# Pairwise field products on one core: whole units of sums for one engine each, and another order of gathers and folds

### Which function is being tuned?

```python
e = jnp.stack([tbl_0[ids[:, 0]], ..., tbl_31[ids[:, 31]]], axis=1)      # (512, 32, 64)
rows, cols = np.triu_indices(32, k=1)                                   # 496 pairs
pij = jnp.einsum('bpe,dpe,bpd->bp', e[:, rows, :], kernel, e[:, cols, :])
z = pij @ W.T + b                                                       # (512, 256)
h = jnp.concatenate([z, dense_ctx], axis=1)                             # (512, 272)
h = jnp.maximum(h @ W_top1 + b_top1, 0.0)                               # (512, 512)
h = jnp.maximum(h @ W_top2 + b_top2, 0.0)                               # (512, 256)
y = h @ W_top3                                                          # (512, 1)
```

### Which lines change?

- The sums of a unit are no longer split. `share_sums` goes through the units with a running balance, in which VectorE pays 1 for a pair and 2 for an instruction and ScalarE 3.3 for a pair, and gives each unit whole to the engine that would have less. Only the very last unit is split, two thirds to VectorE.
- GpSimd folds 0, 1, 5 and 17 units in the four tiles, 23 in all, where it folded 6 in each, 24 in all.
- All 32 gathers of the second tile follow those of the first at once. Those of the third come as one block ahead of the second tile's one fold, and wait for the products of the first tile. Of the fourth, 8 come ahead of the folds of the third tile and 5 behind each.
- VectorE clears `pij`, and ScalarE its accumulators `act_ps`, between tiles, since the units of one buffer are now another engine's in the next tile.
- At the end, the four matmuls of the dense context are issued ahead of the last transposes and not behind them.

```diff
--- before.py
+++ after.py
@@ -58,28 +58,61 @@
     return next(u for u, unit in enumerate(UNITS_OF) if unit[0] == m)
 
 
-ACT_SHARE = 0.535
-POOL_UNITS = (14, 18, 21, 27, 31, 35)
+
+POOL_UNITS = ((), (35,), (11, 17, 23, 29, 35), (3, 5, 7, 9, 11, 14, 15, 17, 20, 21, 23, 25, 27, 29, 31, 33, 35))
 POOL_LEVELS = (32, 16, 8)
 POOL_LAG = 5
-EARLY_GATHERS = 14
-assert all(not UNITS_OF[u][3] for u in POOL_UNITS)
-
-
-def dve_fields(u):
-
-    if u in POOL_UNITS:
-        return UNITS_OF[u][2]
-    own = [0 if v in POOL_UNITS else UNITS_OF[v][2] for v in range(u + 1)]
-    share = round(sum(own) * (1 - ACT_SHARE)) - round(sum(own[:u]) * (1 - ACT_SHARE))
-    return min(max(1, share), UNITS_OF[u][2])
-
-
-def act_pairs(u):
-    m, i0, n, extra = UNITS_OF[u]
-    if u in POOL_UNITS:
+
+EARLY_GATHERS, GATHERS_EACH = (32, 32, 8, 0), (0, 0, 5, 0)
+assert sum(a + b * len(c) for a, b, c in zip(EARLY_GATHERS, GATHERS_EACH, POOL_UNITS)) >= (TILES - 1) * FIELDS
+assert all(not UNITS_OF[u][3] for units in POOL_UNITS for u in units)
+
+
+def pooled(g):
+
+    return g >= 0 and g % UNITS in POOL_UNITS[g // UNITS]
+
+
+
+
+PAIR_WEIGHT, STEP_WEIGHT, ACT_WEIGHT = 1.0, 2.0, 3.3
+
+
+def share_sums():
+
+    fields = []
+    for tile in range(TILES):
+        dve = act = 0.0
+        for u, (m, i0, n, extra) in enumerate(UNITS_OF):
+            pairs = 2 * n * PAIR_WEIGHT
+            dve += STEP_WEIGHT + pairs + 2 * extra
+            act += ACT_WEIGHT * extra
+            if pooled(tile * UNITS + u):
+                fields.append(n)
+                dve += STEP_WEIGHT + pairs * POOL_LEVELS[-1] / DIM
+            elif tile * UNITS + u == TOTAL - 1:
+                fields.append(2 * n // 3)
+            elif act + ACT_WEIGHT * pairs <= dve + STEP_WEIGHT + pairs:
+                fields.append(0)
+                act += ACT_WEIGHT * pairs
+            else:
+                fields.append(n)
+                dve += STEP_WEIGHT + pairs
+    return fields
+
+
+DVE_FIELDS = share_sums()
+
+
+def dve_fields(g):
+    return DVE_FIELDS[g]
+
+
+def act_pairs(g):
+    m, i0, n, extra = UNITS_OF[g % UNITS]
+    if pooled(g):
         return []
-    own = [(half, i) for half in range(2) for i in range(dve_fields(u), n)]
+    own = [(half, i) for half in range(2) for i in range(dve_fields(g), n)]
     return own + [(1, n)] * extra + [(1, n + 1)] * (m == 1)
 
 
@@ -89,18 +122,16 @@
 
 def sums_behind(g):
 
-    def pooled(v):
-        return v >= 0 and v % UNITS in POOL_UNITS
-
     after_last = range(g - POOL_LAG + 1, g) if g == TOTAL - 1 else []
     own = [g - 1] if g > 0 and not pooled(g - 1) else []
-    return own + [v for v in (g - POOL_LAG, *after_last) if pooled(v)] + [g] * (g == TOTAL - 1)
+    found = own + [v for v in (g - POOL_LAG, *after_last) if pooled(v)] + [g] * (g == TOTAL - 1)
+    return [v for v in found if dve_fields(v)]
 
 
 DVE_ORDER = [v for g in range(TOTAL) for v in sums_behind(g)]
-ACT_ORDER = [g for g in range(TOTAL) if act_pairs(g % UNITS)]
-POOL_ORDER = [g for g in range(TOTAL) if g % UNITS in POOL_UNITS]
-assert sorted(DVE_ORDER) == list(range(TOTAL)) and POOL_LAG < PRODUCT_BUFFERS
+ACT_ORDER = [g for g in range(TOTAL) if act_pairs(g)]
+POOL_ORDER = [g for g in range(TOTAL) if pooled(g)]
+assert sorted(DVE_ORDER) == [g for g in range(TOTAL) if dve_fields(g)] and POOL_LAG < PRODUCT_BUFFERS
 
 
 def through(order, g):
@@ -313,8 +346,11 @@
             pool.affine_select(out=ident[:, :], in_=ident[:, :], compare_op=ALU.not_equal, fill=1.0,
                                base=0, pattern=[[-1, 128]], channel_multiplier=1).then_inc(ident_ready, 1)
 
-            def gather(tile, fields):
-                for f in fields:
+            def gather(first, end):
+                for n in range(first, min(end, TILES * FIELDS)):
+                    tile, f = divmod(n, FIELDS)
+                    if f == 0 and tile >= 2:
+                        pool.wait_ge(product_ready, (tile - 1) * UNITS)
                     group = f * groups_of(tile) // FIELDS
                     pool.indirect_dma_start(
                         emb[tile % 2][:, f * DIM:(f + 1) * DIM], None, tables[f],
@@ -332,18 +368,16 @@
                                        terms[:, :, left:2 * left], ALU.add).then_inc(pool_added, 1)
 
             pool.wait_ge(ids_loaded[0], 16)
-            gather(0, range(FIELDS))
+            gather(0, FIELDS)
             pool.wait_ge(ids_loaded[1], 16)
+            begun = FIELDS
             for tile in range(TILES):
-                following = tile + 1 < TILES
-                if following:
-                    pool.wait_ge(product_ready, tile * UNITS)
-                    gather(tile + 1, range(EARLY_GATHERS))
-                each = (FIELDS - EARLY_GATHERS) // len(POOL_UNITS)
-                for c, u in enumerate(POOL_UNITS):
+                gather(begun, begun + EARLY_GATHERS[tile])
+                begun += EARLY_GATHERS[tile]
+                for u in POOL_UNITS[tile]:
                     add_products(tile * UNITS + u)
-                    if following:
-                        gather(tile + 1, range(EARLY_GATHERS + c * each, EARLY_GATHERS + (c + 1) * each))
+                    gather(begun, begun + GATHERS_EACH[tile])
+                    begun += GATHERS_EACH[tile]
 
         @block.tensor
         def _(pe):
@@ -452,16 +486,16 @@
             for c in range(LAST_PIJ_BLOCKS):
                 add_z(c)
 
+            pe.wait_ge(product_ready, TOTAL)
+            for o in range(H1 // 128):
+                pe.matmul(h1_ps[o], w1c_sb[:, o * 128:(o + 1) * 128], ctx_sb[:, TILES * ROWS:(TILES + 1) * ROWS],
+                          start=True, stop=False)
+
             pe.wait_ge(dve_summed, through(DVE_ORDER, TOTAL - 1))
             pe.wait_ge(act_copied, TILES + 1)
             transpose_pij(TILES - 1, LAST_PIJ_BLOCKS).then_inc(last_mm, 1)
             pe.wait_ge(last_act, 2)
             add_z(LAST_PIJ_BLOCKS).then_inc(last_mm, 1)
-
-            pe.wait_ge(product_ready, TOTAL)
-            for o in range(H1 // 128):
-                pe.matmul(h1_ps[o], w1c_sb[:, o * 128:(o + 1) * 128], ctx_sb[:, TILES * ROWS:(TILES + 1) * ROWS],
-                          start=True, stop=False)
 
             pe.wait_ge(last_act, 3)
             pe.wait_ge(last_dve, 1)
@@ -491,19 +525,22 @@
         @block.vector
         def _(dve):
             dve.memset(act_ps[:, :], 0.0).then_inc(sums_zeroed, 1)
+            dve.memset(zeros[:, :], 0.0).then_inc(sums_zeroed, 1)
             for h in range(2):
                 dve.memset(pij[h][:, :], 0.0).then_inc(sums_zeroed, 1)
 
             def sum_products(g):
                 u = g % UNITS
                 m, i0, n, extra = UNITS_OF[u]
-                terms = product_view(g)[:, :, 0:dve_fields(u), :]
-                if u in POOL_UNITS:
+                terms = product_view(g)[:, :, 0:dve_fields(g), :]
+                if pooled(g):
                     dve.wait_ge(pool_added, (POOL_ORDER.index(g) + 1) * len(POOL_LEVELS))
                     terms = terms[:, :, :, 0:POOL_LEVELS[-1]]
 
                 dve.wait_ge(product_ready, g + 1)
-                dve.tensor_reduce(pij_view(g)[:, :, i0:i0 + dve_fields(u)], terms, AX.X, ALU.add)\
+                if u == 0 and g >= 2 * UNITS:
+                    dve.wait_ge(sums_zeroed, 3 + g // UNITS)
+                dve.tensor_reduce(pij_view(g)[:, :, i0:i0 + dve_fields(g)], terms, AX.X, ALU.add)\
                    .then_inc(dve_summed, 1)
 
             for g in range(TOTAL):
@@ -511,6 +548,7 @@
                 m, i0, n, extra = UNITS_OF[u]
                 if u == 0 and tile >= 2:
                     dve.wait_ge(job_done, job_number(("tail", tile - 2, *TAIL_PARTS[10])) + 1)
+                    dve.memset(pij[tile % 2][:, :], 0.0).then_inc(sums_zeroed, 1)
                 if g >= PRODUCT_BUFFERS:
                     dve.wait_ge(act_summed, through(ACT_ORDER, g - PRODUCT_BUFFERS))
                     dve.wait_ge(dve_summed, through(DVE_ORDER, g - PRODUCT_BUFFERS))
@@ -553,10 +591,10 @@
             def sum_products(g):
                 u = g % UNITS
                 m, i0, n, extra = UNITS_OF[u]
-                if not act_pairs(u):
+                if not act_pairs(g):
                     return
                 act.wait_ge(product_ready, g + 1)
-                for half, i in act_pairs(u):
+                for half, i in act_pairs(g):
                     j = 2 * m + half
                     own = i > n
                     terms = own_pair(g) if own else product_view(g)[:, half, i, :]
@@ -597,15 +635,17 @@
                     act.copy(pij_t[:, 0:LAST_PIJ_BLOCKS, :].rearrange("q c b -> q (c b)"),
                              job_ps[0:PBLOCK, 0:LAST_PIJ_BLOCKS * ROWS]).then_inc(last_act, 1)
                 if g == 0:
-                    act.wait_ge(sums_zeroed, 3)
+                    act.wait_ge(sums_zeroed, 4)
                 elif u == 0:
-                    act.wait_ge(act_copied, tile)
+                    act.wait_ge(act_zeroed, tile)
```

(4 more changed lines are left out.)

### What does the profiler show before the change?

One profiled execution on the slowest core, in us unless ns is written; L12 is line 12 of the kernel. 1 busy time (PEld: TensorE's weight loads), 2 busy tenths in 40 slices (PEclk: granted clock), 3 DMA queues, 4 the chain that ended last, 5 costly groups with the idle time before them and its releaser, 6 DMA issues.

```text
span 279.7 us, 4962 instructions
## 1 busy us (share of the span) xinstructions
PE 208.7 (75%) x1000; PEld 108.0 (39%) x1000; DVE 212.7 (76%) x323; ACT 207.6 (74%) x1839; POOL 179.0 (64%) x206
## 2 busy tenths in 40 slices
PE   0069578008697698998966979998879979987486
PEld 0035232003243255553332545543325545532475
DVE  2028797009799999899999994799999956999601
ACT  1018797007788999889989997599899992998721
POOL 5777777788888877888887778868860032334200
PEclk9999899755979999999999995999999977999958
DMA  3467799510101011001100110010100000000000
GB/s 94 122 166 231 254 342 302 130 25 15 20 16 20 19 23 32 16 21 20 20 14 20 28 28 19 18 19 9 20 15 4 0 4 0 1 1 0 4 0 0
DMA packets 8688, 14.62 MB, mean 52 GB/s; under 512 B 3637, under 2 KB 4277, under 8 KB 8658
## 3 DMA queue, kind: packets, MB, share of 16 engines
q1 hardware_dynamic: 4562, 10.09, 11.5%
q0 software_dynamic: 4096, 4.20, 7.5%
HBM read 14.28 MB, written 0.00 MB: 51 GB/s over the span
## 4 chain that ended last, share of the span: by engine, by line
ACT 28%; PE 25%; POOL 20%; DVE 15%; issue 11%; DMA 1%; DVEq 0%; ACTq 0%; POOLq 0%
ACT product L564 24%; POOL emb L319 18%; PE t_ps L428 12%; DVE product L520 11%; DVE pij L506 4%; PE job_ps L389 4%; POOL product L331 2%; PE job_ps L392 2%; PE job_ps L399 2%; PE t_ps L470 1%; ACT emb_t L550 1%; PE t_ps L463 1%; DMA ids_sb<-ids 1%; ACT pij_act L608 1%; PE job_ps L366 1%
## 5 line engine op out<-in xcount | busy, mean ns | idle before, releaser
L564 ACT ACTIVATE product<-product 128x64 f32<-128x64 f32 x888 | 188.8, 440 | 24.8 <-DVE product L520 24.6
L520 DVE TENSOR_TENSOR product<-t_ps,emb 128x1024 f32<-128x1024 f32 (+4 forms) x156 | 158.3, 1021 | 34.1 <-PE t_ps L428 20.2
L564 ACT ACTIVATION_READ_ACCUMULATOR product<-product 128x1 f32 x888 | 181.6, 355 | 0.0
L428 PE MATMUL t_ps<-k_sb,emb_t 64*128 64x512 f32 (+5 forms) x624 | 150.0, 588 | 35.5 <-DVE product L520 32.7
L319 POOL DMA_INDIRECT emb<-tbl,ids_sb x128 | 121.2, 947 | 37.2 <-issue 32.6
L428 PEld LDWEIGHTS t_ps<-k_sb,emb_t 64*128 64x128 f32 x624 | 58.3, 201 | 100.8 <-issue 83.3
L506 DVE TENSOR_REDUCE pij<-product 128x6 f32<-128x384 f32 (+5 forms) x156 | 72.9, 474 | 17.1 <-POOL product L331 17.1
L331 POOL TENSOR_TENSOR product<-product 128x512 f32<-128x512 f32 (+3 forms) x72 | 57.1, 793 | 43.7 <-DVE product L520 39.6
L358 PE MATMUL job_ps<-ident,emb 128*128 128x128 f32 x64 | 12.1, 304 | 22.6 <-DMA emb<-tbl,ids_sb 21.9
L550 ACT COPY emb_t<-job_ps 128x512 f32<-128x512 f32 (+1 forms) x20 | 13.1, 657 | 19.7 <-PE job_ps L358 19.7
L358 PEld LDWEIGHTS job_ps<-ident,emb 128*128 128x128 f32 x64 | 6.9, 147 | 33.4 <-DMA emb<-tbl,ids_sb 17.4
(11 more groups left out here) (44 smaller groups left out, 57.9 us busy)
## 6 DMA issues: line engine op xcount, KB each, us to landing
k_sb<-k_cols SPq DMA_DIRECT2D x4, 640.0 KB, 8.3
emb<-tbl,ids_sb POOLq DMA_INDIRECT x128, 2.5
k_sb<-k_cols SPq DMA_DIRECT2D x2, 576.0 KB, 4.7
k_sb<-k_cols SPq DMA_DIRECT2D x2, 554.5 KB, 4.6
k_sb<-k_cols SPq DMA_DIRECT2D x2, 469.5 KB, 5.1
k_sb<-k_cols SPq DMA_DIRECT2D x2, 448.0 KB, 4.1
k_sb<-k_cols SPq DMA_DIRECT2D x1, 555.0 KB, 6.4
w1z_sb<-w SPq DMA_DIRECT2D x1, 512.0 KB
```

The source lines that it names most:

```text
L428: done = pe.matmul(t_ps[g % T_BUFFERS][:, half, 0:width], rows[own, m, :], k_sb[own, at:at + width], start=True, stop=True)
L520: done = dve.tensor_tensor(product[g % PRODUCT_BUFFERS][:, 0:2 * width].rearrange("p (h x) -> p h x", h=2), t_ps[g % T_BUFFERS][:, :, 0:wi ...
L564: done = act.activation(terms, terms, ACT.Copy, accum_out=act_ps[:, q:q + 1])
```

### How fast was the old version?

| | before |
|---|---|
| median of 3 runs | 277.15 us (276.8 to 280.73) |
| profiled execution, its own time | 281.54 us |
| its span | 279.7 us |
| granted TensorE clock, mean | 0.915 |
| TensorE (PE) busy | 208.7 us, 75% |
| VectorE (DVE) busy | 212.7 us, 76% |
| ScalarE (ACT) busy | 207.6 us, 74% |
| GpSimd (POOL) busy | 179.0 us, 64% |

### Faster or slower?

New time over old: 0.957, so faster.

| | before | after |
|---|---|---|
| median | 278.86 us (4 runs, 276.8 to 280.73) | 267.10 us (4 runs, 264.8 to 267.69) |
| ratio | | 0.957, 95% interval 0.948 to 0.966 |
| profiled execution, its own time; span | 281.54 us; 279.7 us | 264.8 us; 262.9 us |
| granted TensorE clock, mean | 0.915 | 0.942 |
| VectorE busy | 212.7 us, 76% | 205.9 us, 78% |

The kernel is 4.3% faster. A ratio with an interval leaves out executions more than 1.5% above the fastest of the same kernel, so it is not exactly the quotient of the medians beside it. The profiled executions differ by more (16.8 us of span) than the medians do (11.8 us): the one of before is one of the longest of its kernel, the one after the shortest of its own.

What follows compares the result with a forecast made beforehand. It took VectorE's wait for GpSimd's folds to bound the first tile, then mainly ScalarE's pairs. Gains 12 - 4 + 0 + 6 + 1.5 = 15.5 us off 277.15 us gave about 261.5, plus 2 us: 263.5 us, range 256 to 270.

Steps and rivals of the forecast that it cites:

- Main cause: First tile: VectorE idles 15.27 us waiting for GpSimd's folds behind gathers; with those folds removed, the wait goes.
- The first tile's end: First tile: 140 pairs left on ScalarE at 47 us cost 30 us; ends near 82, not 94.2: 12 gained.
- Second tile, 4 us lost: Second tile: ScalarE gets about 257 pairs, 55 us, with other work 59 us against 55.0 us: 4 us lost.
- Third tile, no change: Third tile: about 246 pairs on ScalarE, 57 us; the tile stays near its 58.1 us.
- Last tile, 6 us gained: Last tile: 17 units folded by GpSimd, some 213 pairs on ScalarE; 53 us instead of 59 us: 6 us gained.
- The end, 1.5 us: End of the kernel: the context matmuls leave the end chain, gaining 1.5 us of 2.07 us.
- Whole units, 2 us lost: Whole kernel: 2 us added for whole units that leave one of the two engines waiting.
- The other side: ScalarE becomes the bound everywhere, last tile's folds come late: 278 us (within 2%: 0.08; slower by over 2%: 0.03).

### Why was the prediction right?

The forecast was 263.5 us (256 to 270), 0.951 of the 277.15 us known then; measured were 267.1 us against 278.86 us, 0.957. The main step had the right mechanism; two smaller steps were mis-sized, and part of the closeness is luck. Point by point:

**Main cause.** The prediction said that VectorE's wait for GpSimd's folds in the first tile goes, and that this tile then ends 12 us earlier. In the kernel before, VectorE stood 15.27 us, from 47 to 62.7 us, waiting for a fold of GpSimd. With no fold there, the wait goes and the first tile ends at 82.2 us in place of 94.2 us. This is the cause of the measured outcome: the kernel before with only the first tile's folds removed took 265.8 us against 279.4 us, and the changed kernel with the six folds put back there, behind 14 gathers as before, took 281.5 us against 267.1 us, with a wait of 14.11 us in the same place. All other parts of the change together bring nothing on top of it: the folds' removal alone reaches 265.8 us and the whole change 267.1 us.

**The first tile's end.** "Near 82 us" was right to the microsecond, and in part by luck. The way to it was sound: it was summed from what ScalarE has left to do at 47 us, and not taken as the wait's length. But the terms, 47 us, 30 us for 140 pairs at 0.214 us and 3 us of copies, make 80 us and not 82. In the changed kernel ScalarE had about 150 of its 256 pairs left at 47 us, and the tile took 35.2 us more, of which ScalarE was busy for 33.7 us. So the pairs were about ten too few, 2 us, and the total had been written 2 us above its terms. TensorE's clock belongs to the cost of the wait too: after the idle stretch it was granted 0.50 from 60 to 70 us, and 1.00 in the same stretch with the folds removed. No run separates its part.

**Why the fold came late.** GpSimd's timeline of the kernel before, with the last gathers ahead of the fold (start, us, engine, line, operation):

```profile
...
56.60 0.94 POOL L319 DMA_INDIRECT emb<-tbl,ids_sb  x1 [0.30 <-issue]
57.85 0.94 POOL L319 DMA_INDIRECT emb<-tbl,ids_sb  x1 [0.30 <-issue]
59.10 0.94 POOL L319 DMA_INDIRECT emb<-tbl,ids_sb  x1 [0.30 <-issue]
60.07 2.05 POOL L331 TENSOR_TENSOR product<-product 128x512 f32<-128x512 f32 x2
```

A gather takes 0.94 us and 0.30 us to the next, 1.25 us apart, and fourteen of them stand ahead of the fold. The fold starts the moment the last gather is issued: it waited for its place in GpSimd's queue, not for data, since with the folds placed ahead of the gathers the same fold began at 42.67 us in place of 60.07 us. The Trainium skill, "PSUM — Partial Sum Buffer", section "Engine vs sequencer instructions", says that the queues of ScalarE, VectorE and GpSimd are strictly first in, first out; these two traces agree.

**Load as well as order.** The prediction spoke of folds behind gathers. With the same folds ahead of the gathers the wait for folds fell to 2.6 us and the kernel still took 282.5 us against 279.4 us: TensorE then waited 22.1 us for the second tile's gathers, all of it before the first tile's end. The program asks for these gathers early: in the changed kernel three of the four groups of the second tile's fields, 24 gathers, are transposed before the first tile ends (their copies start at 62.1, 69.1 and 78.8 us). An estimate from these rows: 24 gathers 1.25 us apart and six folds of about 2.6 us are 46 us of GpSimd's time behind the first tile's gathers, which end near 43 us, while the rest of the tile takes 38 us from there with no folds (it ends at 80.9 us). By this estimate no order fits them all in, but only one order was tried, and how much of the 12 us a finer order would win is not shown. As for moving the gathers instead, the Trainium skill, "GPSIMD Engine Reference", section "8. Key points", calls GpSimd the only option for indirect gathers. No run here tried another engine.

**Second tile, 4 us lost.** Right: 55.0 us became 59.1 us. ScalarE's pairs there rose from 222 to 256, and its sums from 48.0 us to 55.6 us with no idle time before them. With both middle tiles put back to six folds and 224 pairs on ScalarE each (and their gathers placed to suit), they took 107.0 us in place of 115.7 us and the kernel 258.9 us. So the change left some 8 us lying that it could have had.

**Third tile, no change.** It took 56.7 us in place of 58.1 us, near the forecast, but the 58.1 us hold a loss of clock. Stretches of the kernel before, the second and the third tile (busy time and count of TensorE, its weight loads, VectorE, ScalarE and GpSimd; the granted clock is the third number from the end):

```profile
94.00:149.00 55.00, 47.42 (x254) 24.40 (x250) 52.48 (x80) 51.30 (x461) 45.02 (x51) 1.00 0.11 20
149.00:207.00 58.00, 50.41 (x252) 26.03 (x250) 52.35 (x80) 51.14 (x461) 45.54 (x52) 0.94 0.10 20
```

The same work (461 ScalarE instructions in both) took 3 us more. The mean of 0.94 is a short drop and not a lower clock all through: from 170 to 175 us TensorE was granted 0.50, its level of 1.2 GHz in place of 2.4 GHz, while it was busy all the time. The same eight matmuls on the chain of waits, in the second, the third and the last tile of the kernel before (start, us, what), show it:

```profile
...
115.33 1.60 PE t_ps L428 x8
...
171.32 3.07 PE t_ps L428 x8
...
229.51 3.07 PE t_ps L428 x8
...
```

The prediction had no term for this. Against the 55.0 us that the unchanged code takes in this tile at a clock of 1.00 (in the kernel with only the first tile's folds removed), the changed third tile loses 1.7 us, where the prediction put nothing.

**Last tile, 6 us gained.** The size was right in the profiled executions (59.0 to 52.9 us), the reason only in part; this is the step that was most mis-sized. The changed kernel with six folds there in place of 17 took 55.1 us, so the eleven folds give 2.2 us there, and its median was only 1.0 us longer, within the noise. About 3 us of the 6 are clock: this tile's unchanged code took 59.0 us at a granted clock of 0.93 and 55.9 us at 0.99, in the kernel before and in the same kernel without the first tile's folds:

```profile
207.00:266.00 59.00, 49.09 (x244) 25.40 (x241) 50.78 (x75) 50.61 (x460) 15.20 (x19) 0.93 0.01 3
```

```profile
191.00:247.00 56.00, 45.56 (x242) 23.80 (x240) 50.36 (x75) 50.78 (x459) 14.77 (x19) 0.99 0.01 3
```

**The end, 1.5 us.** About right: the matmuls of the dense context took 2.07 us between the last sum's layer and the next; after the change TensorE idles 0.5 us there, and the end took 12.0 us in place of 13.4 us. No run undid this part alone. **Whole units, 2 us lost.** Not seen in the sum: with the units split again, at the same number of pairs on ScalarE in three tiles and 208 in place of 216 in the last, the kernel took 267.0 us, the same as with whole units. In the first tile alone whole units did cost 2.5 us; the last was 4.4 us longer without them, and why is open.

**The 3.6 us between forecast and result.** Part is the start: the kernel before had a median of 277.15 us when the forecast was made and of 278.86 us afterwards, 1.7 us. The gain was forecast at 13.7 us and measured at 11.8 us. The tiles were read from a profiled execution of 281.54 us, well above the median, with two drops of the clock in it: the one in the third tile hid a loss, and the one in the last tile was booked as a gain. (The steps also add up to 261.65 us, which was written as about 261.5.) An estimate with both drops taken out, against 55.0 and 55.9 us for the third and the last tile: 12.0 - 4.1 - 1.7 + 3.0 + 1.4 = 10.6 us, near the 11.8 us of the medians, where the tiles of the two profiled executions as they stand give 16.8 us. No run tested this apart.

**The other side.** The fear that ScalarE becomes the bound came true in the middle tiles (the chain of waits has ScalarE at 56% of the span, after 28%), at 4 us in one of them, and not at the 12 us it would have needed. The 17 folds of the last tile didn't stall it: VectorE's sums have 0.0 us of idle time before them there.

### What carries over to other kernels?

Work handed to an idle engine waits behind all that stands in that engine's queue. Count that engine's load in the stretch where the consumer needs the result, not over the whole kernel: GpSimd was 64% busy in all, yet by the estimate above had some 46 us of work for less than 40 us in the first tile. Price a removed wait by what is left to do after it on the engine that is then the bound (30 us and more on ScalarE here), not by its length. Test the parts of a change one by one: here one part held the whole gain, and giving another part back made the kernel 8 us faster still. And read tile times from one profiled execution only down to its distance from the median: here two tiles were each 3 us longer by their clock alone.

### What was not expected of the hardware?

The granted clock dropped for some microseconds in two tiles of one execution and not in the tile before them with the same work, and with each drop the tile took about 3 us more: 58.1 us at a mean of 0.94 against 55.0 us at 1.00, and 59.0 us at 0.93 against 55.9 us at 0.99. It happened in the steady tiles, with TensorE 87% busy (50.41 of 58 us). Both drops came soon after the same short idle stretch: TensorE stood 1.68 us for ScalarE up to 167.1 us and was at 0.50 from 170 to 175 us, and stood 1.68 us again up to 225.2 us and was at 0.50 from 230 to 232.5 us. In the second tile this stretch was 1.20 us, with no drop. But in the kernel with only the first tile's folds removed TensorE stood 1.68 us in the same place, up to 153.8 and up to 208.8 us, and was granted 1.00 behind both. It also differs between executions of one kernel: the kernel before had a span of 274.3 us at a mean clock of 0.938 in one and 282.9 us at 0.903 in another. What decides it, these runs don't show.
